# Output projection: twelve sums of weight quarters on GpSimd instead of VectorE

## The chip, the cores and the metric

The kernel runs on one core of a Trainium2 chip. The metric is the device time of one execution in microseconds (us), as the median of several runs; smaller is better.

## The reference

A cross-attention layer is followed by a sparse feed-forward layer. `x` is 16 batches of 100 tokens by 1,024; the change lies in the last line of the attention, the output projection:

```
out = einsum('bhgqk,bkhd->bqhgd', attn, v)
out = out.reshape(b, q_len, N_HEADS * HEAD_DIM)    # 32 heads of 128
return out @ Wo                                    # Wo is 4096 x 1024
...
x = x + attention(layernorm(x), ctx, ...)
x = x + ffn(layernorm(x), ...)
```

All inputs and results are float32. With 1,600 tokens the projection is a product of 1,600 x 4,096 by 4,096 x 1,024.

## The kernel before, in words

The stages run one after another, each as a block of programs for the engines: keys and values, queries, attention, **output projection** (`project_out`), second norm, hidden layer, down projection. A stage ends when all its engines have ended.

**How a product is made.** Every float32 matrix is cut into a high part (written by ScalarE, a rounded copy) and a low part (written by VectorE: the value minus its high part), and TensorE makes three products of parts for one product of matrices. Two-by-two blocks are multiplied with seven block products instead of eight, so sums and differences of blocks are made ahead: of the left side (`sum_left`, for each unit) and of the weights (`sum_w`, once for each part).

**Tiling.** The 4,096 rows of `Wo` are taken in four parts of 1,024 (`WO_PARTS = 4`). In each part the 1,600 tokens are taken in seven units (`WO_UNITS = 7`): unit x = 1 is a tail of 64 tokens, the six others ("pairs") are 256 tokens each. `where(u)` gives the part and x of unit u. A pair unit has seven block products i = 0 to 6, each of 12 matmuls of 128x512 (L2472). The results of the first three parts are added to x in DRAM by accumulating DMAs that GpSimd issues (`send`, L2429); the last part stores the final sum (L2431).

**The order in a pair unit**, written out by hand for each engine as loops over u and i. VectorE waits for product i, then does what `evacuate(u, i)` says, then prepares operands for the products to come (`low_then_sums`). The lines that matter here:

- `evacuate`, i = 1: `u2` = bank B + `s1`. i = 4: `s1` = bank B + `s1`, then tile `c22` = bank D + `s1`. i = 5: tile `c21`. i = 6: tile `c12` (all L2677). ScalarE takes `c11` after i = 2 (L2555) and the copy `s1` after i = 0 (L2563).
- `low_then_sums(n)`: the low part of operand n (L2614: wo_l), and at four places the left sums `sum_left` 0 and 1 (L2652, L2655: wo_sf), 2 (L2657: wo_raw), 3 (L2661: wo_sf). Operands lie in a ring of five, so an operand is made about five products ahead of its use.
- TensorE waits before product 6 for `c22`, because product 6 is added on top of bank D, which `c22` has to read first; before product 4 it waits for `u2`, before product 2 for `s1`:

```
if i == 4:
    pe.wait_ge(by_dve, dve_at[u, "u2"])
if i == 6:
    pe.wait_ge(by_dve, dve_at[u, "c22a" if last_part else "c22"])
```

- `sum_w(part, n)`, n = 0 to 3: the four differences of weight quarters for a part, each 128 partitions x 2,048 float32, in place in the quarters' buffers in SBUF (L2640; the trace calls them `shared`). For parts 1 to 3 they are made during the part before, at these (x, i), after the evacuation and the operands of that product:

```
if part + 1 < WO_PARTS and (x, i) in ((3, 3), (4, 0), (4, 3), (5, 0)):
    sum_w(part + 1, ((3, 3), (4, 0), (4, 3), (5, 0)).index((x, i)))
```

- The new part's weights then go into the operand slots in units x = 6 and x = 0 (`high_w`, ScalarE, L2551, and `low_w`, VectorE, L2624), and SyncE loads the second version of two quarters in x = 6 (`load_w`).

GpSimd does nothing else in this stage than issue the stores of each unit, in the order of the tiles `c11`, `c22`, `c21`, `c12` (k = 0, 3, 2, 1), each when its tile is ready.

Of the kernel before, what the change touches and what calls it, by code (L numbers as in the profile page):

```python
# [5 lines left out]
ALU = mybir.AluOpType  # L6
# [2162 lines left out]
WO_PARTS, WO_UNITS = 4, 7  # L2169
# [3 lines left out]
def wo_stores(k, u):  # L2173

    part, x = divmod(u, WO_UNITS)
    return WO_STORES[k] * part + (x if k < 2 or x < 2 else x - 1)
# [10 lines left out]
def load_wo_quarter(engine, wo, part, rows, cols, to, landed):  # L2187

    view = wo.rearrange("(q i k p) (j n) -> q i j p k n", q=WO_PARTS, i=2, p=P, j=2)
    engine.dma_start(to, view[part, rows, cols]).then_inc(landed, 16)  # L2190


def load_wo_left(engine, left, part, lo, n, to, landed):

    view = left.rearrange("(q k) d t -> q d k t", q=WO_PARTS)
    engine.dma_start(to[:, :, :n], view[part][:, :, lo:lo + n]).then_inc(landed, 16)


def project_out(nc, sem, left, left_stored, rows, weights, out, xa, raw0, x_landed, raw_landed, x1_started, stored,
# [11 lines left out]


    heads, _, tokens = left.shape
    per = heads // WO_PARTS
    half, cols = per // 2, 512
# [6 lines left out]
    def where(u):  # L2222

        part, x = divmod(u, WO_UNITS)
        return part, x

    def is_tail(u):
        return u % WO_UNITS == 1

    def first_tile(u):  # L2230
        x = u % WO_UNITS
        return lone if x == 1 else 2 * (x if x == 0 else x - 1)

    def height(u):
        return tail if is_tail(u) else P
# [13 lines left out]
    def done(u, i):  # L2249

        return product0[u] + i + 1
# [38 lines left out]
    w_high, w_low, t_made = sem("wo_w_high"), sem("wo_w_low"), sem("wo_t_made")  # L2290
# [5 lines left out]
    def filled(engine, u, name):  # L2296

        if (u, name) in act_at:
            engine.wait_ge(by_act, act_at[u, name])
        else:  # L2300
            engine.wait_ge(by_dve, dve_at[u, name])
# [7 lines left out]
    def refilled(part, k):  # L2309

        return 12 + 7 * (part - 1) + k + 1

    def refill_at(u, i):

        part, x = where(u)
        if x == WO_UNITS - 1 and part + 1 < WO_PARTS:
            return part + 1, REFILL_AT.get(i)
        if x == 0 and part:
            return part, REFILL_AT.get(7 + i)
        return part, None  # L2320

    def landed_at(x, part, second=False):

        if x in (0, 2):
            return 16 * (2 * part + 1 if second or part == 0 else 2 * part)
        return 16 * (part + 1 if x in (1, 3) else part)

    with ExitStack() as mem:
# [10 lines left out]
        X = [xa[:, i * half * cols:(i + 1) * half * cols].rearrange("p (k n) -> p k n", k=half) for i in range(4)]  # L2339
# [22 lines left out]
        def at_tile(u, k):  # L2362
            i, j = divmod(k, 2)
            lo = (first_tile(u) + i) * P
            return out[lo:lo + height(u), j * cols:(j + 1) * cols]

        @block.sync
        def _(sp):
            def load_raw(u):
                if u >= 2:  # L2370

                    sp.wait_ge(l_low, op0[u - 2] + n_ops[u - 2])
                part = where(u)[0]
                lo, n = first_tile(u) * P, height(u) * (1 if is_tail(u) else 2)
                b = (lo + n - 1) // rows
                G = WO_PARTS * b + part
                sp.wait_ge(left_stored[G % 2], 16 * (2 + G // 2))
                load_wo_left(sp, left, part, lo, n, raw[u % 2], raw_landed[u % 2])

            def load_w(x, part, i, j):  # L2380
                load_wo_quarter(sp, weights, part, i, j, X[x], x_landed[x])

            def load_partial(u, k):
                sp.wait_ge(stored[k], 16 * wo_stores(k, u))
                before = [count_at[e] for e in count_events if e[0] < u and e[1] == k]
                if before:
                    sp.wait_ge(counted, before[-1])
                sp.dma_start(o[:height(u), k, :], at_tile(u, k)).then_inc(partial[k], 16)

            load_raw(1)  # L2390
            sp.wait_ge(l_low, 4)
            load_raw(2)
            for u in range(NU):
                part, x = where(u)
                last_part = part == WO_PARTS - 1
                for i in range(n_products[u]):
                    if last_part and i == 0:
                        for k in (0, 1) if is_tail(u) else (0, 3, 2):
                            load_partial(u, k)
                    if i == 1 and 3 <= u + 2 < NU:  # L2400
                        load_raw(u + 2)
                    if last_part and not is_tail(u) and i == 2:
                        load_partial(u, 1)
                    if x == 2 and i == 2 and not last_part:
                        if part:
                            sp.wait_ge(w_low, refilled(part, 6))
                        else:
                            sp.wait_ge(w_low, T3_LOW)
                        load_w(1, part + 1, 0, 0)
                        load_w(0, part + 1, 0, 1)  # L2410
                        load_w(2, part + 1, 1, 1)
                        load_w(3, part + 1, 1, 0)
                        load_w(4, part + 1, 0, 0)
                    if x == WO_UNITS - 1 and i == 2 and not last_part:
                        sp.wait_ge(w_low, refilled(part + 1, 1))
                        load_w(2, part + 1, 1, 0)
                    if x == WO_UNITS - 1 and i == 4 and not last_part:
                        sp.wait_ge(w_low, refilled(part + 1, 2))
                        load_w(0, part + 1, 1, 1)
                    if u == NU - 1 and i == 3:  # L2420
                        sp.wait_ge(w_low, refilled(part, 6))
                        ahead(sp)

        @block.gpsimd
        def _(pool):
            def send(u, k):
                filled(pool, u, TILE_OF[k])
                if where(u)[0] < WO_PARTS - 1:
                    pool.dma_start(at_tile(u, k), o[:height(u), k, :], accum_op=ALU.add).then_inc(stored[k], 16)  # L2429
                else:  # L2430
                    pool.dma_start(at_tile(u, k), o[:height(u), k, :]).then_inc(stored[k], 16)  # L2431

            pool.wait_ge(x1_started, 16)
            for u in range(NU):
                if u == 0:
                    order = (0, 2, 1, 3)
                elif is_tail(u):
                    order = (1, 0)
                else:
                    order = (0, 3, 2, 1)  # L2440
                for k in order:
                    send(u, k)
                if u == WO_UNITS * (WO_PARTS - 1) + 1:
                    pool.wait_ge(w_low, refilled(WO_PARTS - 1, 6))
                    beside(pool)
# [165 lines left out]
        def _(dve):  # L2611
# [13 lines left out]

            def sum_w(part, n):

                if part:
                    for x in ((0, 1), (2,), (3,), ())[n]:
                        dve.wait_ge(x_landed[x], landed_at(x, part))  # L2630
                elif n == 0:
                    dve.wait_ge(w_low, PLAIN_W[1, 1])
                elif n == 1:
                    dve.wait_ge(w_low, PLAIN_W[3, 1])
                if n in (1, 2):
                    dve.wait_ge(t_made, 4 * part + n)
                if n == 3:
                    dve.wait_ge(t_made, 4 * part + 2)
                to, a, b = ((0, 0, 1), (2, 2, 0), (3, 3, 2), (1, 2, 1))[n]
                dve.tensor_tensor(X[to], X[a], X[b], ALU.subtract).then_inc(t_made, 1)  # L2640
# [136 lines left out]
            for u in range(2, NU):  # L2777
                part, x = where(u)
                for i in range(n_products[u]):
                    dve.wait_ge(prod, done(u, i))  # L2780
                    if is_tail(u):
                        evacuate_tail(u, i)
                    else:
                        evacuate(u, i)
                    for n in prepared[product0[u] + i]:
                        low_then_sums(n)
                    to, k = refill_at(u, i)
                    if k is not None:
                        low_w(*REFILL[k], refilled(to, k))
                    if part + 1 < WO_PARTS and (x, i) in ((3, 3), (4, 0), (4, 3), (5, 0)):  # L2790
                        sum_w(part + 1, ((3, 3), (4, 0), (4, 3), (5, 0)).index((x, i)))


class Ahead:
# [426 lines left out]
```

## Time and profile before

| what | value |
|---|---|
| median of three runs | 3427.14 us |
| lowest and highest run | 3423.37 and 3428.53 us |
| the profiled execution's own time | 3421.36 us |
| its span in the trace | 3419.2 us |
| TensorE busy | 96% |
| VectorE busy | 72% |
| ScalarE busy | 47% |
| GpSimd busy | 32% |

The busy share is that of the whole span. Busy time says little by itself: an engine may be idle or late without harm as long as nobody waits for it. In the timelines a row is a run of like instructions with its start and length in us; the bracket at its end tells how long its engine sat idle before it and which work ended that idle time. In the names, PE is TensorE, PEld its weight load, DVE VectorE, ACT ScalarE, POOL GpSimd and SP SyncE; a q behind the name is the engine's queue.

### The profile page before, as it was taken

Reading aid. Unit: us, or ns where it says so; the run is one execution under the profiler, and the core shown is the slowest. Engines: PE = TensorE matmul, PEld = TensorE weight load, DVE = VectorE, ACT = ScalarE, POOL = GpSimd, SP = SyncE. Lnnn points to the kernel's source line nnn. Section 1 sums busy time; section 2 is a strip of 40 time slices with the busy share of each in tenths; the row PEclk is TensorE's granted clock in tenths of the full one; section 3 lists DMA queues with packets and bytes.
Section 4 is the critical chain, followed back from the end, with each engine's and each line's share of the span. In section 5 each row is a group of like instructions: output and inputs, shape, how many; then the busy total and the mean of one; then the engine's idle time right before and its main releaser. Section 6 shows DMA issues by size and latency. Waiting matters only on the chain. (4 is left out here: it accounts for less than half of the span.)

```text
span 3419.2 us, 51424 instructions
## 1 busy us (share of the span) xinstructions
PE 3291.1 (96%) x17962; PEld 2934.9 (86%) x17962; DVE 2451.1 (72%) x4042; ACT 1617.3 (47%) x3353; POOL 1105.5 (32%) x1299
## 2 busy tenths in 40 slices
PE   8999999899999899999999899999969999999998
PEld 7888888799999899999999777777769999977877
DVE  6555566766866577777777676667757999978776
ACT  5333344434433477777777533323257666621120
POOL 0000000000000377777777311112122555446554
PEclk9999999999999999999999999999989999999999
DMA  4333333464444344434443466565635888899888
GB/s 145 104 108 99 99 97 102 130 179 125 110 127 120 113 113 115 112 93 113 118 113 91 133 160 154 136 170 149 160 128 205 288 286 285 286 331 346 293 292 300
DMA packets 425492, 566.43 MB, mean 166 GB/s; under 512 B 168724, under 2 KB 291092, under 8 KB 425140
## 3 DMA queue, kind: packets, MB, share of 16 engines
q1 hardware_dynamic: 362356, 351.33, 34.1%
q0 software_dynamic: 61840, 210.14, 19.9%
q8 instruction: 126, 2.06, 0.3%
q10 hardware_dynamic: 1072, 2.10, 0.2%
q14 instruction: 98, 0.80, 0.1%
HBM read 430.64 MB, written 139.40 MB: 167 GB/s over the span
## 5 line engine op out<-in xcount | busy, mean ns | idle before, releaser
L2472 PE MATMUL wo_bank<-wo_w,wo_l 128*128 128x512 f32 (+1 forms) x2124 | 493.1, 394 | 21.3 <-DVE wo_out L2677 21.3
L2472 PEld LDWEIGHTS wo_bank<-wo_w,wo_l 128*128 128x128 f32 (+1 forms) x2124 | 392.7, 185 | 121.5 <-issue 26.4
L322 PE MATMUL kv_bank<-kv_wo,operands 128*128 128x512 f32 x2016 | 477.9, 393 | 2.5 <-ACT kv_scratch L434 2.5
L844 PE MATMUL pr_bank<-pr_xo,operands 128*128 128x400 f32 x2304 | 433.9, 348 | 19.8 <-DVE pr_u L971 10.1
L322 PEld LDWEIGHTS kv_bank<-kv_wo,operands 128*128 128x128 f32 x2016 | 375.7, 188 | 79.1 <-issue 2.9
L844 PEld LDWEIGHTS pr_bank<-pr_xo,operands 128*128 128x128 f32 x2304 | 423.9, 190 | 22.7 <-issue 12.9
L1911 PE MATMUL hid_acc<-x1t,hid_w 128*128 128x304 f32 x2688 | 401.3, 306 | 9.5 <-DVE hid_w L2027 9.3
L1911 PEld LDWEIGHTS hid_acc<-x1t,hid_w 128*128 128x128 f32 x2688 | 383.3, 191 | 11.9 <-DVE hid_w L2027 6.3
L3046 PE MATMUL w_acc<-w_w,w_l 128*128 128x512 f32 (+1 forms) x1680 | 384.3, 391 | 5.2 <-DVE w_l L2995 5.2
L3046 PEld LDWEIGHTS w_acc<-w_w,w_l 128*128 128x128 f32 (+1 forms) x1680 | 308.2, 184 | 80.9 <-DVE w_l L2995 5.2
L27 PE MATMUL scores<-kt,q_parts 128*128 128x462 f32 x1152 | 336.2, 400 | 2.1 <-ACT probs L1402 1.7
L1273 POOL TENSOR_SCALAR probs<-probs,inverse 128x461 f32<-128x461 f32 x400 | 263.5, 659 | 207.3 <-DVE inverse L1440 169.9
L1402 ACT ACTIVATE probs<-scores,negmax 128x461 f32<-128x461 f32 x400 | 258.2, 646 | 38.4 <-DVE negmax L1433 37.2
L1723 POOL DMA_INDIRECT shared<-in_L_ffn_w2t_dram,idx x160 | 218.2, 1364 | 172.3 <-DVE total L1738 121.0
L1983 ACT ACTIVATE hid_equal<-gate,hid_top 128x64 bf16<-128x64 f32 x728 | 234.1, 734 | 83.5 <-DVE hid_top L2036 83.5
L1433 DVE TENSOR_REDUCE negmax<-scores 128x1 f32<-128x461 f32 x400 | 251.3, 628 | 22.8 <-PE scores L1310 22.7
L1326 PE MATMUL turned<-ident,probs 128*128 128x128 f32 x1600 | 239.9, 272 | 1.5 <-POOL probs L1273 1.5
L1738 DVE SCALAR_TENSOR_TENSOR total<-shared,value,total 128x1024 f32<-128x1024 f32 x160 | 201.4, 1282 | 46.5 <-DMA shared<-in_L_ffn_w2t_dram,idx 46.0
L1326 PEld LDWEIGHTS turned<-ident,probs 128*128 128x128 f32 x1600 | 201.8, 142 | 20.7 <-POOL probs L1273 2.6
L27 PEld LDWEIGHTS scores<-kt,q_parts 128*128 128x128 f32 x1152 | 188.3, 190 | 11.1 <-ACT probs L1402 2.7
L1444 DVE TENSOR_TENSOR pt_first<-turned,pt_first 128x512 fp32r<-128x512 f32 x192 | 132.2, 689 | 84.6 <-ACT pt_first L1396 83.5
L2429 POOL DMA_DIRECT2D x_scratch<-wo_out x78 | 67.3, 867 | 356.1 <-DVE wo_out L2677 175.4
(262 smaller groups left out, 5449.8 us busy)
## 6 DMA issues: line engine op xcount, KB each, us to landing
pair_raw<-in_L_xattn_Wq_dram SPq DMA_DIRECT2D x64, 512.0 KB, 6.0
q_scratch<-pr_out SPq DMA_DIRECT2D x128, 200.0 KB, 2.4
o_scratch<-o_stage SPq DMA_DIRECT2D x64, 400.0 KB, 3.4
q_raw<-q_scratch SPq DMA_DIRECT2D x64, 384.0 KB, 3.1
wo_raw<-o_scratch SPq DMA_DIRECT2D x24, 1024.0 KB, 5.7
x_scratch<-wo_out POOLq DMA_DIRECT2D x96, 256.0 KB, 4.5
stage<-in_ctx_dram SPq DMA_DIRECT2D x45, 512.0 KB, 4.0
shared<-in_L_xattn_Wo_dram SPq DMA_DIRECT2D x22, 1024.0 KB, 10.4
```

What stands on the lines that cost most here:

```text
L27: last = pe.matmul(out, left(a, c), right(b, c), start=(c == 0 and (a, b) == PAIRS[0]), stop=(c == chunks - 1 and (a, b) == PAIRS[-1]))
L322: last = pe.matmul(bank[:, BANK[i], :], so[:, i, a, c, :], wo[i][:, e, c, :], start=(not opened and c == 0 and (a, e) == PAIRS[0]), stop=( ...
L844: last = pe.matmul(bank[:, BANK[i], :width], wo[:, i, a, c, :], xo[i][:, e, c, :], start=(not opened and c == 0 and (a, e) == PAIRS[0]), s ...
L1273: pool.tensor_scalar(probs[:, I % RB, :kv], probs[:, I % RB, :kv], inverse[:, I % RB:I % RB + 1], 1.0, ALU.mult, ALU.mult).then_inc(scaled, 1)
L1326: last = pe.transpose(turned[:n, j % TB, k, :], probs[:, j % RB, at:at + n], ident[:, :])
L1402: act.activation(probs[:, I % RB, :kv], scores[:, I % SB, :kv], ACT.Exp, bias=negmax[:, I % RB:I % RB + 1], accum_out=total[:, I % RB:I % ...
L1433: dve.tensor_reduce(negmax[:, I % RB:I % RB + 1], scores[:, I % SB, :kv], AX.X, ALU.max, negate=True).then_inc(s_max, 1)
L1723: return pool.indirect_dma_start(row[:, :], None, (self.w1 if kind == "in" else self.w2t)[:, :], bass.IndirectOffsetOnAxis(self.idx[:, s, ...
L1911: pe.matmul(acc[:, t, :width], w[p][:, a, c, :], x1t[:, b, c, t * width:(t + 1) * width], start=(c == 0 and (a, b) == PAIRS[0]), stop=False)
L1983: last = act.activation(equal[x_half][:, x % pair, :, at + x // pair], values[:, x, :], ACT.Sign, bias=top[:, a * per + x:a * per + x + 1])
L2472: last = pe.matmul(acc(u, b, height(u)), operand(n, a)[:, c, :], w[:, slot, e, c, :], start=(opens and c == 0 and (a, e) == PAIRS[0]), sto ...
L3046: last = pe.matmul(acc[:heights[t], n % AB, h * cols:(h + 1) * cols], l[u % LB][:, a, k, :heights[t]], w[:, b, c % slots_w, h * cols:(h + ...
```

## The change

For parts 1 to 3 the sums of weight quarters are taken out of VectorE's program and put into GpSimd's. There each sum stands behind the store of one tile: sum 0 behind the store of `c22` in unit x = 3, sum 1 behind that of `c11` in x = 4, sum 2 behind that of `c21` in x = 4, sum 3 behind that of `c11` in x = 5. The four sums of part 0 stay on VectorE. SyncE gets one wait more, for the fourth sum, before it loads a quarter's second version in x = 6.

```
@@ SyncE
                     if x == WO_UNITS - 1 and i == 2 and not last_part:
+                        sp.wait_ge(t_made, 4 * (part + 2))
                         sp.wait_ge(w_low, refilled(part + 1, 1))
                         load_w(2, part + 1, 1, 0)
@@ GpSimd
+            def sum_w(part, n):
+
+                for x in ((0, 1), (2,), (3,), ())[n]:
+                    pool.wait_ge(x_landed[x], landed_at(x, part))
+                if n:
+                    pool.wait_ge(t_made, 4 * part + (2 if n == 3 else n))
+                to, a, b = ((0, 0, 1), (2, 2, 0), (3, 3, 2), (1, 2, 1))[n]
+                pool.tensor_tensor(X[to], X[a], X[b], ALU.subtract).then_inc(t_made, 1)
...
                 for k in order:
                     send(u, k)
+                    part, x = where(u)
+                    if part + 1 < WO_PARTS and (x, k) in ((3, 3), (4, 0), (4, 2), (5, 0)):
+                        sum_w(part + 1, ((3, 3), (4, 0), (4, 2), (5, 0)).index((x, k)))
@@ VectorE
             def sum_w(part, n):
 
-                if part:
-                    for x in ((0, 1), (2,), (3,), ())[n]:
-                        dve.wait_ge(x_landed[x], landed_at(x, part))
-                elif n == 0:
+                if n == 0:
                     dve.wait_ge(w_low, PLAIN_W[1, 1])
...
                     if k is not None:
                         low_w(*REFILL[k], refilled(to, k))
-                    if part + 1 < WO_PARTS and (x, i) in ((3, 3), (4, 0), (4, 3), (5, 0)):
-                        sum_w(part + 1, ((3, 3), (4, 0), (4, 3), (5, 0)).index((x, i)))
```

VectorE's program in unit 3 of the first part, from the end of its work for product 3 to the tile c21 of product 5, before the change (L2640 is a sum of weight quarters, 128x2048; L2677 are the evacuations; the others make operands):

```order
2561 L2657 TENSOR_TENSOR wo_raw<-wo_raw 128x4x128
2562 L2640 TENSOR_TENSOR shared<-shared 128x2048
2563 L2677 TENSOR_TENSOR wo_s<-wo_bank,wo_s 128x512
2564 L2677 TENSOR_TENSOR wo_out<-wo_bank,wo_s 128x512
2565 L2614 TENSOR_TENSOR wo_l<-wo_raw,wo_l 128x512
```

With the change the same stretch reads:

```order
2561 L2667 TENSOR_TENSOR wo_raw<-wo_raw 128x4x128
2562 L2687 TENSOR_TENSOR wo_s<-wo_bank,wo_s 128x512
2563 L2687 TENSOR_TENSOR wo_out<-wo_bank,wo_s 128x512
2564 L2627 TENSOR_TENSOR wo_l<-wo_raw,wo_l 128x512
2565 L2687 TENSOR_TENSOR wo_out<-wo_bank,wo_s 128x512
```

The sum of 2,048 columns ahead of the two adds of product 4 (`s1`, then the tile `c22`) is gone, and nothing has taken its place on VectorE.

GpSimd's program for units 3, 4 and the first store of 5 in the first part, with the change (L2430 is the store of a tile, L2441 a sum; before the change the same stretch holds the stores alone, in the same order):

```order
747 L2430 DMA x_scratch<-wo_out 128x512 [waits wo_by_act]
748 L2430 DMA x_scratch<-wo_out 128x512 [waits wo_by_dve]
749 L2441 TENSOR_TENSOR shared<-shared 128x2048 [waits wo_x_landed1,wo_x_landed0]
750 L2430 DMA x_scratch<-wo_out 128x512 [waits wo_by_dve] x2
751 L2430 DMA x_scratch<-wo_out 128x512 [waits wo_by_act]
752 L2441 TENSOR_TENSOR shared<-shared 128x2048 [waits wo_t_made,wo_x_landed2]
753 L2430 DMA x_scratch<-wo_out 128x512 [waits wo_by_dve] x2
754 L2441 TENSOR_TENSOR shared<-shared 128x2048 [waits wo_t_made,wo_x_landed3]
755 L2430 DMA x_scratch<-wo_out 128x512 [waits wo_by_dve]
756 L2430 DMA x_scratch<-wo_out 128x512 [waits wo_by_act]
757 L2441 TENSOR_TENSOR shared<-shared 128x2048 [waits wo_t_made]
```

Each sum now stands between two stores of GpSimd's queue, and the stores behind it are issued after it.

## Rows read from the trace of the kernel before

**Rows 1.** Page: busy time of each engine; TensorE's matmuls of the output projection.

```profile
PE 3291.1 (96%) x17962; PEld 2934.9 (86%) x17962; DVE 2451.1 (72%) x4042; ACT 1617.3 (47%) x3353; POOL 1105.5 (32%) x1299
...
L2472 PE MATMUL wo_bank<-wo_w,wo_l 128*128 128x512 f32 (+1 forms) x2124 | 493.1, 394 | 21.3 <-DVE wo_out L2677 21.3
```

**Rows 2.** Timeline of TensorE in the output projection: start, us, work, idle before.

```profile
2014.23 19.32 PE L2472 MATMUL wo_bank<-wo_w,wo_l 128*128 128x512 f32 x84 [1.00 <-DVE wo_out L2677]
2034.56 38.35 PE L2472 MATMUL wo_bank<-wo_w,wo_l 128*128 128x512 f32 x168 [1.01 <-DVE wo_out L2677]
...
2303.77 38.36 PE L2472 MATMUL wo_bank<-wo_w,wo_l 128*128 128x512 f32 x168 [1.00 <-DVE wo_out L2677]
```

**Rows 3.** Timeline of GpSimd: the store of c11 in units 3, 4, 5, 6.

```profile
2006.00 0.86 POOL L2429 DMA_DIRECT2D x_scratch<-wo_out  x1 [7.21 <-ACT wo_out L2555]
...
2026.32 0.86 POOL L2429 DMA_DIRECT2D x_scratch<-wo_out  x1 [7.20 <-ACT wo_out L2555]
...
2046.64 0.86 POOL L2429 DMA_DIRECT2D x_scratch<-wo_out  x1 [7.20 <-ACT wo_out L2555]
...
2065.68 0.86 POOL L2429 DMA_DIRECT2D x_scratch<-wo_out  x1 [7.20 <-ACT wo_out L2555]
```

**Rows 4.** Timeline of VectorE: sum 0 and the tile c22 in unit 3.

```profile
2010.40 2.29 DVE L2640 TENSOR_TENSOR shared<-shared 128x2048 f32<-128x2048 f32 x1
2012.61 0.68 DVE L2677 TENSOR_TENSOR wo_s<-wo_bank,wo_s 128x512 f32<-128x512 f32 x1
2013.39 0.69 DVE L2677 TENSOR_TENSOR wo_out<-wo_bank,wo_s 128x512 f32<-128x512 f32 x1
```

**Rows 5.** Timeline of VectorE: unit 5 from product 1 to the next unit's product 0.

```profile
2044.34 0.68 DVE L2677 TENSOR_TENSOR wo_u<-wo_bank,wo_s 128x512 f32<-128x512 f32 x1
...
2046.97 0.69 DVE L2614 TENSOR_TENSOR wo_l<-wo_raw,wo_l 128x512 fp32r<-128x512 f32 x1 [1.35 <-ACT wo_l L2530]
2047.58 0.69 DVE L2652 TENSOR_TENSOR wo_sf<-wo_raw 128x512 f32<-128x512 f32 x1
2048.30 0.69 DVE L2655 TENSOR_TENSOR wo_sf<-wo_sf,wo_raw 128x512 f32<-128x512 f32 x1
2049.84 0.69 DVE L2614 TENSOR_TENSOR wo_l<-wo_sf,wo_l 128x512 fp32r<-128x512 f32 x1 [0.85 <-ACT wo_l L2530]
2050.44 0.68 DVE L2657 TENSOR_TENSOR wo_raw<-wo_raw 128x512 f32<-128x512 f32 x1
2051.19 0.69 DVE L2677 TENSOR_TENSOR wo_s<-wo_bank,wo_s 128x512 f32<-128x512 f32 x1
2051.98 0.69 DVE L2677 TENSOR_TENSOR wo_out<-wo_bank,wo_s 128x512 f32<-128x512 f32 x1
...
2053.91 0.69 DVE L2677 TENSOR_TENSOR wo_out<-wo_bank,wo_s 128x512 f32<-128x512 f32 x1 [0.63 <-PE wo_bank L2472]
2054.62 0.69 DVE L2614 TENSOR_TENSOR wo_l<-wo_sf,wo_l 128x512 fp32r<-128x512 f32 x1
...
2060.57 0.69 DVE L2614 TENSOR_TENSOR wo_l<-wo_raw,wo_l 128x512 fp32r<-128x512 f32 x1 [2.53 <-ACT wo_l L2530]
```

**Rows 6.** Groups by line and shape on GpSimd: one input, and sums of two inputs.

```profile
L1232 POOL TENSOR_TENSOR q_parts<-q_raw,q_parts 128x384 fp32r<-128x384 f32 x128 | 130.2, 1018 | 0.0
...
L1228 POOL TENSOR_SCALAR q_parts<-q_raw 128x384 fp32r<-128x384 f32 x128 | 63.8, 515 | 0.8 <-DMA q_raw<-q_scratch 0.8
L1250 POOL TENSOR_TENSOR v<-v_raw,v 128x512 fp32r<-128x512 f32 x48 | 61.8, 1291 | 1.1 <-ACT v L1382 1.1
```

**Rows 7.** Timeline of SyncE: the loads of quarters in unit 6.

```profile
2068.03 7.18 SPq L2190 DMA_DIRECT2D shared<-in_L_xattn_Wo_dram  x2
```

**Rows 8.** Line L1422 of VectorE in the attention: ns of one, least, median, most.

```profile
L1422 DVE TENSOR_TENSOR kt<-kb,kt x62: 636/639/641, 1157.7 to 1870.8; 128x461 fp32r<-128x461 f32 x62
```

**Rows 9.** Timelines of GpSimd and VectorE in the last part: a write-only instruction.

```profile
2384.75 3.12 POOL L1464 MEMSET shared<- 128x3584 f32 x1
...
2385.11 0.69 DVE L2614 TENSOR_TENSOR wo_l<-wo_raw,wo_l 128x512 fp32r<-128x512 f32 x1 [0.77 <-ACT wo_l L2530]
```

## The prediction

> **What bounds the kernel now.** I read the busy times first, then TensorE's timeline through the output projection, and then the two engines that the change touches. TensorE is busy for 96% of the span [rows 1], so only what TensorE waits for can cost time. In this stage its matmuls waited 21.3 us in all, every time for VectorE [rows 1]. TensorE's timeline shows where. Six of the 13 waits are 1.00 or 1.01 us, two in each of the first three parts, each ahead of the last block product (i = 6) of units x = 3 and x = 4 (the first two and the last of the six stand in [rows 2]). The other seven belong to units x = 6 and 0, where the weights are refilled, and to the last part; the change moves nothing there.
>
> Why these six: product 6 waits for the tile c22. In unit 3 VectorE starts a weight sum of 2.29 us at 2010.40, and behind it come the two adds that end in c22 at 2014.08; TensorE goes on at 2014.23 [rows 2, 4]. In unit 5, with no sum at this place, c22 is done at 2052.67, and product 5 ends only about 2053.85 (VectorE's next add, 2053.91, waited for it) [rows 5]. So c22 has 1.2 us of slack without a sum, and a sum takes more than that away.
>
> The full price of one such wait is read from the store of c11, which marks the same point in each unit. Unit 3 to 4 takes 20.32 us, 4 to 5 20.32, and 5 to 6, without the wait, 19.04 [rows 3]. One wait therefore lengthens its unit by 1.28 us: 1.00 of idle time, and 0.28 in which the array fills again.
>
> **The change, part by part.**
>
> *Off VectorE.* Twelve sums of 2.29 us [rows 4] make 27.5 us of VectorE's time, but only the sums at (3, 3) and (4, 3) stand ahead of c22. Without them the six waits go: 6 x 1.28 = 7.7 us gained. What is late next in that place? Nothing before product 5 itself, by the 1.2 us of unit 5. The sums at (4, 0) and (5, 0) delay u2: with a sum ahead of it u2 is done at 2045.02, and product 4, which needs it, starts when product 3 ends, two intervals of 2.72 us (a seventh of 19.04) before 2053.85, at 2048.4 [rows 5]. That has 3.4 us of slack, so taking these sums away gives nothing.
>
> *Onto GpSimd.* The sum has no row there. Its sums of two inputs take 1,018 ns for 384 columns and 1,291 ns for 512 [rows 6]: 2.13 ns a column above a base of 200 ns, hence 200 + 2,048 x 2.13 = 4.6 us (an estimate). GpSimd's queue is empty enough: it sat 7.2 us idle before the stores shown [rows 3]. Stores queued behind a sum go out up to 4.6 us late; a tile's buffer is written again one unit, 19 us, later, so that costs nothing. The fourth sum ends by 2046.64 + 0.87 + 4.6 = 2052.1, or by 2054 if it has to wait, and SyncE's load behind its new wait is issued at 2068.03 [rows 3, 7]: 14 us of cover. ScalarE reads the sums in unit 6, after 2060. The first-part sums are untouched.
>
> *Beside VectorE.* Here is the cost that decides, and the trace of before does not show it: a GpSimd instruction that reads SBUF for 4.6 us beside VectorE instructions that read both inputs from SBUF. That is what most of VectorE's work in the stage does (wo_l, wo_sf, wo_raw; the L2677 adds read one input from PSUM). Two rows come near, one from each side. In the attention, where GpSimd reads SBUF much of the time, VectorE's L1422 takes 636 to 641 ns 62 times, but one of its inputs (kb) is in PSUM [rows 8]. In the last part VectorE's wo_l, both inputs in SBUF, keeps its 0.69 us beside a GpSimd instruction of 3.12 us, but that one is a memset that reads nothing [rows 9]. So the price lies between nothing and a wait of VectorE for the whole sum. A gain beyond the six waits is excluded, since no other of TensorE's waits loses its cause.
>
> The full wait, in the times of unit 5 [rows 3, 5]: the c11 store is issued from 2046.64 to 2047.5, then sum 3 (in unit 4: sum 1) is ready. (a) It gets its turn when the wo_l of 2046.97 ends, at 2047.66, and runs to 2052.2. The two wo_sf then start at 2052.2 instead of 2047.58, 4.6 us late; c22, 5.1 us behind them, is done at 2057.3 and product 6 starts 3.45 us after 2053.85; with 0.28 for the refill, 3.7. (b) It slips in only after the pair of wo_sf, at 2049.0, and runs to 2053.6. The wo_l of 2049.84 is then 3.8 us late, c22 is done at 2056.4, and the wait is 2.6 + 0.28 = 2.9. I take the middle, 3.3 us, at six places (sum 1 and sum 3 of three parts): 19.8 us, with ends 17 and 22.
>
> Sums 0 and 2 stand behind c22 and c21 and cost nothing even so. In the same times sum 0 would run from 2053.9 to 2058.5 and sum 2 from about 2055.9 to 2060.5. VectorE's two-input work waits behind them, but TensorE needs it only from the next unit's product 3 on (2053.85 + 4 x 2.72 = 2064.7), and by 2061.8 VectorE has caught up, because it idles 2.53 us ahead of the wo_l of 2060.57 [rows 5].
>
> Sum for the full wait: 19.8 - 7.7 = **+12** us (ends 17 - 7.7 = +9 and 22 - 7.7 = +14.5); for no contact at all: **-7.7** us. I take the full wait. The rows do not force it: both near rows show no disturbance, and each lacks one of the two conditions. Two things lean that way. First, a small part of the wait is enough: the slack of 1.2 us is soon used, and a delay of c22 of 2.2 us (1.0 of idle beyond the slack, 0.28 of refill) already pays back the whole gain, against 3.8 to 4.6 us in the full wait. Second, GpSimd pays for a second input: 384 columns take 515 ns with one and 1,018 ns with two [rows 6], while VectorE takes 0.69 us for 512 with two [rows 5]. GpSimd's inputs seem to come one after the other by one way in, which would then be held for the length of the sum.
>
> A rule speaks on this by itself. The Trainium skill, "SBUF — State Buffer", section "Who interferes with whom", says that VectorE's second SBUF input comes through a read interface shared with GpSimd, and of the shared pair: "Whoever issues first gets the shared pair for the whole instruction; the other **fully blocks** (not throttle)"; a GpSimd instruction that only writes is excepted. By that rule the time is the one forecast here, without it the one 20 us lower. The memset row agrees with its exception; no row of before shows its main case.
>
> **Against the runs.** The sum stands on the profiled execution: 3421.4 + 12 = 3433.4 us. That execution is 5.8 us below the median of the runs, whose spread is 5.2. Set on the median: 3427.1 + 12 = **3439 us**.
>
> **The rivals.**
>
> 1. *No contact: faster.* VectorE's two-input instructions run beside the sum at their 0.69 us. Then the six waits go and nothing comes: 3427.1 - 7.7 = 3419.4 us. For it: both near rows [rows 8, 9]. Against it: neither has both conditions. It decides in the place of the sums at (4, 0) and (5, 0): as long as c22 comes less than 1.2 us late there, this is the time.
> 2. *Partial slowing.* Both engines go on, with VectorE's two-input work at half speed during a sum. From 2047.58 to about 2052 the two wo_sf, wo_l and wo_raw then lose about 2.3 us, c22 is 1.1 us past its slack, and the wait is some 1.3 us with the refill: 6 x 1.3 = 7.8 against 7.7 gained, 3427 us. Against it: VectorE's instructions show hardly any spread in this trace (636 to 641 ns over 62) [rows 8], so engines here seem either to miss each other or to hold each other off whole.
> 3. *The gain was never there*, because c22 would be late for another reason. Unit 5 speaks against it: without a sum at that place TensorE does not wait [rows 3, 5]. I count it into the second rival, with the same time.
>
> **How the numbers follow.** Full wait 0.58, partial or nothing gained 0.17, no contact 0.25. The predicted time is the first, 3439 us; its own range is 3434 to 3444 (ends +9 and +14.5, widened by 2 us below for the spread of the runs and by 2.4 above). Leaving out "no contact" would leave out 0.25, more than 2 in 10, so the range goes down to 3419.4 less 2.4: 3417 to 3444. A measurement of this kernel can tell about 0.2%, 6.9 us, from no change. The full wait is beyond that with 0.92 (+9 at its lower end): 0.53, and partial slowing adds 0.03 for a heavier one: slower 0.56. No contact gives -7.7, just past the bound, so faster with 0.6: 0.15, and 0.02 from partial slowing: faster 0.17. The rest, 0.27, is the same.
>
> **What would show it.** Right: the six waits of 1.00 us ahead of product 6 in unit 3 are gone, while TensorE waits some 2.6 to 3.5 us ahead of product 6 in units 4 and 5 of the first three parts; in VectorE's timeline the wo_sf or wo_l behind the c11 store of units 4 and 5 starts only when GpSimd's sum has ended, or shows a duration of several us; GpSimd's sums take about 4.6 us; the units of x = 4 and 5 last 22 to 23 us and unit 3 19.04. Wrong: VectorE's wo_sf at 0.69 us on time beside a running sum, and units of 19.04 us throughout (rival 1); or VectorE's rows at about 1.4 us beside a sum (rival 2). A sum of far more than 4.6 us, or a TensorE wait in unit 6 for a weight quarter, would show a price that I put at nothing.

## The result, and the profile after

The changed kernel takes 3455.77 us (median of 4 runs, 3453.88 to 3458.78) against 3426.36 us before, 29.4 us more: a ratio of 1.0086, interval 1.0070 to 1.0102. Slower was forecast, by 12 us; the time lies above the stated range.

The page of the changed kernel, engines and TensorE's matmuls of the output projection (they answer to [rows 1]):

```profile
PE 3304.6 (96%) x17962; PEld 2944.2 (85%) x17962; DVE 2481.3 (72%) x4030; ACT 1616.5 (47%) x3353; POOL 1163.7 (34%) x1311
...
L2485 PE MATMUL wo_bank<-wo_w,wo_l 128*128 128x512 f32 (+1 forms) x2124 | 504.3, 400 | 38.1 <-DVE wo_out L2687 38.1
```

The same 2,124 matmuls wait 38.1 us for VectorE instead of 21.3, and are busy for 504.3 us instead of 493.1: 16.8 + 11.2 = 28.0 us. The two profiled executions differ by 32.5 us; 4.3 of the rest stand ahead of these matmuls (they start at 1971.00 instead of 1966.67), in work that the change leaves alone. VectorE lost twelve sums of 2.29 us and is yet 30.2 us *busier*. TensorE's timeline, first part (answers to [rows 2]):

```profile
1971.00 65.60 PE L2485 MATMUL wo_bank<-wo_w,wo_l 128*64 128x512 f32 x288
2040.43 20.67 PE L2485 MATMUL wo_bank<-wo_w,wo_l 128*128 128x512 f32 x84 [3.83 <-DVE wo_out L2687]
2064.95 21.98 PE L2485 MATMUL wo_bank<-wo_w,wo_l 128*128 128x512 f32 x84 [3.85 <-DVE wo_out L2687]
```

The wait in unit 3 is gone (65.60 us without one); ahead of product 6 of units 4 and 5 stand waits of 3.83 and 3.85. The other two parts repeat the pattern. And 84 matmuls take 20.67 and 21.98 us where they took 19.32 behind a wait of 1.00 [rows 2].

VectorE in unit 4, from the wo_l behind product 2 to c22, and under it GpSimd's store and sum at the same time (answers to [rows 5] and [rows 3]):

```profile
2029.70 5.72 DVE L2627 TENSOR_TENSOR wo_l<-wo_raw,wo_l 128x512 fp32r<-128x512 f32 x1 [2.53 <-ACT wo_l L2543]
2035.35 0.68 DVE L2662 TENSOR_TENSOR wo_sf<-wo_raw 128x512 f32<-128x512 f32 x1
2036.06 0.69 DVE L2665 TENSOR_TENSOR wo_sf<-wo_sf,wo_raw 128x512 f32<-128x512 f32 x1
2037.60 0.69 DVE L2627 TENSOR_TENSOR wo_l<-wo_sf,wo_l 128x512 fp32r<-128x512 f32 x1 [0.85 <-ACT wo_l L2543]
2038.21 0.68 DVE L2667 TENSOR_TENSOR wo_raw<-wo_raw 128x512 f32<-128x512 f32 x1
2038.81 0.68 DVE L2687 TENSOR_TENSOR wo_s<-wo_bank,wo_s 128x512 f32<-128x512 f32 x1
2039.60 0.69 DVE L2687 TENSOR_TENSOR wo_out<-wo_bank,wo_s 128x512 f32<-128x512 f32 x1
```

```profile
2029.37 0.87 POOL L2430 DMA_DIRECT2D x_scratch<-wo_out  x1 [4.29 <-ACT wo_out L2568]
2029.94 4.93 POOL L2441 TENSOR_TENSOR shared<-shared 128x2048 f32<-128x2048 f32 x1
```

One wo_l of 0.69 us lasts 5.72 and ends 0.55 us after GpSimd's sum. Everything to c22 (2040.29) follows in its usual rhythm, and TensorE goes on at 2040.43. The same stands beside each of the twelve sums: one VectorE instruction of 4.39 to 5.83 us, which otherwise takes 0.69.

Granted clock behind the waits: windows of the changed kernel (columns: us, busy time and count of PE, PEld, DVE, ACT, POOL; then PEclk, DMA share, GB/s):

```profile
2040.40:2045.00 4.60, 4.57 (x14) 3.71 (x15) 4.60 (x4) 0.13 (x1) 4.10 (x3) 0.68 0.70 88
2065.00:2070.00 5.00, 5.00 (x12) 3.94 (x13) 2.20 (x4) 0.00 (x0) 1.75 (x2) 0.50 0.73 96
2184.30:2189.00 4.70, 4.68 (x11) 3.73 (x12) 4.70 (x4) 0.00 (x0) 4.21 (x3) 0.50 0.72 98
```

and windows of the kernel before, behind a wait of 1.00 us in unit 3 and behind one of 3.45 us in unit 6:

```profile
2014.20:2019.00 4.80, 4.77 (x21) 3.98 (x22) 3.67 (x6) 0.64 (x1) 2.46 (x3) 1.00 0.70 97
2076.30:2080.00 3.70, 3.64 (x10) 2.92 (x11) 3.70 (x5) 0.38 (x1) 1.73 (x2) 0.58 1.01 309
```

A granted clock of 0.50 is the lower of TensorE's levels, 1.2 instead of 2.4 GHz: 12 matmuls in 5.0 us, where behind the wait of 1.00 us 21 ran in 4.8. All six new waits are followed by such a stretch (0.50 to 0.68), the six old ones were not (1.00 behind each). Behind the second new wait (2065 to 2070) GpSimd runs no sum, only two stores (1.75 us), and the clock is 0.50 all the same.

### The profile page after: what moved, and what is told of

Its sections match the earlier page's. It is cut to its first block and busy times, and to the rows that moved or that the text cites. A ratio compares the mean times of both kernels' runs of the same rounds, so it can differ in the third digit from the quotient of the medians.

```text
span 3452.1 us, 51427 instructions
## 1 busy us (share of the span) xinstructions
PE 3304.6 (96%) x17962; PEld 2944.2 (85%) x17962; DVE 2481.3 (72%) x4030; ACT 1616.5 (47%) x3353; POOL 1163.7 (34%) x1311
## 3 DMA queue, kind: packets, MB, share of 16 engines
q0 software_dynamic: 61840, 210.14, 19.8%
## 5 line engine op out<-in xcount | busy, mean ns | idle before, releaser
L2485 PE MATMUL wo_bank<-wo_w,wo_l 128*128 128x512 f32 (+1 forms) x2124 | 504.3, 400 | 38.1 <-DVE wo_out L2687 38.1
L2485 PEld LDWEIGHTS wo_bank<-wo_w,wo_l 128*128 128x128 f32 (+1 forms) x2124 | 400.9, 189 | 141.3 <-issue 43.2
```

Source lines behind the costliest of these rows:

```text
L2485: last = pe.matmul(acc(u, b, height(u)), operand(n, a)[:, c, :], w[:, slot, e, c, :], start=(opens and c == 0 and (a, e) == PAIRS[0]), sto ...
```

## The experiments

Each was timed against the kernel before on the same chip.

**Half on GpSimd: sums 0 and 2.** Sums 1 and 3 return to VectorE at their old places. (The lists of places, shortened; the waits of one sum for another follow them.)

```
- GpSimd: (x, k) in ((3, 3), (4, 0), (4, 2), (5, 0))
+ GpSimd: (x, k) in ((3, 3), (), (4, 2), ())
+ VectorE: (x, i) in ((), (4, 0), (), (5, 0))
```

> Sums 0 and 2 on GpSimd (behind c22 in unit 3, behind c21 in unit 4), sums 1 and 3 on VectorE where they were before. Theory (a sum on GpSimd holds VectorE's two-input SBUF instructions off for its whole length, and costs only where that makes c22 late): c22 is never late, the six waits of 1.0 us go and none comes, 3426.4 - 6 x 1.28 = 3418.7 us; VectorE's wo_l or wo_sf behind c22 and c21 still shows some 4 to 6 us. Rival (each sum on GpSimd costs about the same wherever it stands: 29.4 + 7.7 = 37.1 us over twelve, 3.1 each): 3426.4 - 7.7 + 6 x 3.1 = 3437 us.

Measured: 3418.16 us against 3428.46, ratio 0.9976 (0.9966 to 0.9987): faster than either kernel. TensorE's first row and VectorE's two longest instructions in units 3 and 4:

```profile
1984.68 88.33 PE L2485 MATMUL wo_bank<-wo_w,wo_l 128*128 128x512 f32 x389
```

```profile
2016.65 4.39 DVE L2627 TENSOR_TENSOR wo_l<-wo_sf,wo_l 128x512 fp32r<-128x512 f32 x1
...
2036.29 5.72 DVE L2674 TENSOR_TENSOR wo_sf<-wo_raw,wo_sf 128x512 f32<-128x512 f32 x1
```

VectorE is held as long as in the change, but behind c22; TensorE runs 88 us without a wait, and none of the six waits is left in the other two parts either. Holding costs by its place.

**The other half: sums 1 and 3 on GpSimd**, 0 and 2 on VectorE at their old places. The two lists of places change roles.

> The other half: sums 1 and 3 on GpSimd (behind c11 in units 4 and 5), sums 0 and 2 on VectorE at their old places. Theory: all the cost of the change and none of its gain, 3455.8 + 7.7 = 3463.5 us, with waits of 1.0 us in unit 3, of 3.8 us or more in units 4 and 5. Rival (each sum costs the same): 3426.4 + 6 x 3.1 = 3445 us.

Measured: 3464.76 us, ratio 1.0110 (1.0092 to 1.0128), as the theory has it and 20 us above the rival. The two halves are not alike. In unit 4 the two delays add up (sum 1 on GpSimd holds, then sum 2 on VectorE stands ahead of c22), to a wait of 6.02 us:

```profile
2043.09 20.93 PE L2485 MATMUL wo_bank<-wo_w,wo_l 128*128 128x512 f32 x84 [6.02 <-DVE wo_out L2690]
```

**All on GpSimd, other places**: behind c22 and c12 of units 3 and 4.

```
- (x, k) in ((3, 3), (4, 0), (4, 2), (5, 0))
+ (x, k) in ((3, 3), (3, 1), (4, 3), (4, 1))
```

> All four sums of a part on GpSimd, but none between c11 and c22: behind c22 and c12 of units 3 and 4. Theory: the same holding off, but TensorE never waits for it, 3426.4 - 7.7 = 3418.7 us, up to 2 us more if the sums behind c12 reach into the next unit's wo_l after product 2 (they should end 0.7 us after it would have begun, inside c22's slack of 1.2 us). Rival (cost belongs to the sums on GpSimd and to the late stores): 3455.8 us as in the change.

Measured: 3428.69 us, ratio 1.0000 (0.9989 to 1.0011): 27 us below the change, 10 above the theory's figure. TensorE's timeline of the first part:

```profile
2035.59 13.85 PE L2485 MATMUL wo_bank<-wo_w,wo_l 128*128 128x512 f32 x60 [0.36 <-DVE wo_out L2687]
2050.11 5.70 PE L2485 MATMUL wo_bank<-wo_w,wo_l 128*128 128x512 f32 x24 [0.67 <-DVE wo_u L2687]
2056.18 19.31 PE L2485 MATMUL wo_bank<-wo_w,wo_l 128*128 128x512 f32 x84 [0.37 <-DVE wo_out L2687]
```

The sums behind c12 reach further than I allowed: past the slack of c22, and once of u2 (in the third part twice). Three short waits in the first part, three in the second and four in the third come to 4.8 us, and 10 x 0.28 us of refill to 2.8 more. Against the kernel before in the same runs, 3428.46 - 7.7 = 3420.8, 7.9 us are missing; the 7.6 us account for them. The late stores cost nothing that can be seen.

**All on VectorE, other places**: sums 0 and 2 behind product 6 instead of product 3.

```
- (x, i) in ((3, 3), (4, 0), (4, 3), (5, 0))
+ (x, i) in ((3, 6), (4, 0), (4, 6), (5, 0))
```

> All sums on VectorE as before, only sums 0 and 2 moved from behind product 3 to behind product 6 of the same unit, where VectorE sits idle for 2.5 us. Theory (the gain is that of the place, not of less work on VectorE): the six waits of 1.0 us go, 3418.7 us. Rival (VectorE has to be relieved for the gain): 3426.4 us.

Measured: 3420.75 us against 3428.46, ratio 0.9985 (0.9974 to 0.9996). TensorE's first row:

```profile
1984.83 84.48 PE L2472 MATMUL wo_bank<-wo_w,wo_l 128*128 128x512 f32 x372
```

The six waits are gone with VectorE's work unchanged: the gain is there without GpSimd. Its interval and that of the half on GpSimd overlap; which of the two is better stays open.

**Halves of sums 1 and 3 on GpSimd**: the first half behind c11, the second behind c22.

```
+ at = slice(2 * h, 2 * h + 2)
...
+ pool.tensor_tensor(X[to][:, at, :], X[a][:, at, :], X[b][:, at, :],
+                    ALU.subtract).then_inc(t_made if h else t_half, 1)
...
+ step = {(3, 3): (0,), (4, 0): (1, 0), (4, 3): (1, 1), (4, 2): (2,), (5, 0): (3, 0), (5, 3): (3, 1)}
```

> As the change, but sums 1 and 3 are cut into halves of 1,024 columns: the first half behind c11, the second behind c22 of the same unit. Half a sum is about 2.5 us. Theory (the time after a wait, in which TensorE's clock is at its lower level, comes with the length of the wait): c22 is 2.6 us late, less 1.2 of slack: six waits of some 1.4 us, clock granted at 1.00 after them as after the waits of 1.0 us before, 6 x (1.4 + 0.28) - 7.7 = +2.4, 3429 us. Rival (the slow running belongs to GpSimd's sums beside TensorE, not to the wait): 11 us more, 3440 us, with a granted clock of about 0.6 behind these waits too.

Measured: 3433.28 us against 3426.91, ratio 1.0015 (1.0003 to 1.0026), about 5 us more. Five of the six waits are 1.62 to 1.64 us, 0.2 longer than expected, and one is 1.02: 9.2 + 6 x 0.28 - 7.7 = 3.2, inside the interval (1 to 9 us). The 4.5 us behind the first two:

```profile
2034.50:2039.00 4.50, 4.47 (x20) 3.71 (x21) 4.50 (x4) 0.63 (x1) 4.32 (x4) 1.00 0.45 58
...
2055.50:2060.00 4.50, 4.50 (x20) 3.75 (x21) 4.50 (x4) 0.63 (x1) 4.16 (x3) 1.00 0.47 58
```

GpSimd is busy for over 4 us of each of these stretches, with sums for about 3.5 and 2.7 us and with stores, and TensorE keeps its full clock. So GpSimd's work is not what lowers it.

**Pairs of sums on VectorE, GpSimd without any**: 0 and 1 behind product 3 of unit 3, 2 and 3 behind product 3 of unit 4.

```
+ if part + 1 < WO_PARTS and (x, i) in ((3, 3), (4, 3)):
+     sum_w(part + 1, 2 * (x - 3))
+     sum_w(part + 1, 2 * (x - 3) + 1)
```

> All sums on VectorE, GpSimd without any; sums 0 and 1 both behind product 3 of unit 3, sums 2 and 3 both behind product 3 of unit 4. c22 is then 4.4 us later than without sums: six waits of about 3.2 us. Theory (a wait of this length is followed by TensorE's lower clock, whoever causes it): 6 x (3.2 + 0.28 + 1.9) - 7.7 = +24.6, 3451 us, granted clock about 0.6 in the 4 us behind each wait. Rival (it belongs to GpSimd's sums): 6 x 3.5 - 7.7 = +13, 3439 us, clock at 1.00 behind the waits.

Measured: 3449.29 us against 3426.91, ratio 1.0061 (1.0042 to 1.0079). The waits are 3.40 and 3.21 us in each part. Behind the first and the second:

```profile
2020.20:2025.00 4.80, 4.76 (x21) 4.00 (x22) 3.67 (x6) 0.64 (x1) 2.49 (x3) 1.00 0.70 94
2042.70:2047.00 4.30, 4.26 (x12) 3.48 (x13) 2.29 (x4) 0.00 (x0) 1.73 (x2) 0.63 0.68 80
```

Four of the six waits are followed by the lower clock, two (of 3.40 us, in the first and third of the three parts) are not. A wait that VectorE alone causes brings it just as well; that each such wait brings it was too simple. (In the half on GpSimd, too, one of unit 6's waits of 3.44 us is followed by 84 matmuls in 19.29 us, at 1.00.) What tells these waits apart stays open. Expected were 1.9 us for each; the stretches behind the six waits grew by 6.1 us in all (179.1 against 173.0), about 1.5 for each of the four.

**The disputed cost by itself.**

> Not the reference's computation: only twelve VectorE instructions of 128x512 at a time beside one GpSimd instruction of 128x2048, which starts after the second. In turn: VectorE difference of two SBUF inputs beside GpSimd difference (two inputs), copy (one input), memset (none); then VectorE difference with one input in PSUM and VectorE maximum of one SBUF input, each beside the GpSimd difference. Theory (a GpSimd instruction that reads SBUF holds off a VectorE instruction with two SBUF inputs until it has ended): one VectorE instruction of about 5 us in the first stretch, one of about 2.5 us in the second, all 0.69 us in the third, fourth and fifth. Rival (any GpSimd instruction slows any VectorE instruction): the third to fifth are slowed too. Rival (the two share the way in): six or so instructions of 1.4 us instead of one of 5 us.

Instructions of VectorE by line: nanoseconds least/median/most (L74 in the stretches beside GpSimd's difference, copy and memset; L76 with PSUM; L78 the maximum; the windows do not end with the stretches, so they count 10 and 14 instead of 12), and GpSimd's differences beside L74, L76 and L78 (L50):

```profile
L74 DVE TENSOR_TENSOR vd<-va,vb x10: 691/692/4866, 8.0 to 18.7; 128x512 f32<-128x512 f32 x10
...
L74 DVE TENSOR_TENSOR vd<-va,vb x14: 691/692/2259, 18.7 to 29.8; 128x512 f32<-128x512 f32 x14
...
L74 DVE TENSOR_TENSOR vd<-va,vb x14: 691/693/693, 29.8 to 39.3; 128x512 f32<-128x512 f32 x14
...
L76 DVE TENSOR_TENSOR vd<-vps,vb x12: 691/691/692, 40.1 to 48.1; 128x512 f32<-128x512 f32 x12
...
L78 DVE TENSOR_REDUCE vsmall<-va x12: 686/686/687, 48.9 to 56.8; 128x1 f32<-128x512 f32 x12
...
L50 POOL TENSOR_TENSOR gd<-ga,gb x3: 4504/4512/4928, 9.6 to 50.3; 128x2048 f32<-128x2048 f32 x3
```

One instruction held whole beside a GpSimd instruction that reads two inputs (4.87 us) or one (2.26 us); none beside the memset, none with at most one SBUF input. Both rivals are out.

## Why the prediction was wrong

**Right:** which six waits go (none is left in unit 3, which lasts 19.04 us, and with sums 0 and 2 alone on GpSimd none in unit 4), that VectorE's instructions with two SBUF inputs are held whole (not slowed, not untouched), that it hurts behind c11 and not behind c22 or c21, and that queue, stores and loads cost nothing.

**Wrong: the size of one term, "the middle, 3.3 us, at six places ... 19.8 us".** The runs put 37.0 us in its place; units 4 and 5 of the first part last 24.5 and 25.8 us, where 22 to 23 were named.

- *Its idle part was 3.0 us and is 3.84*: six waits come to 23.0 us instead of 18, 5 more. I let the wo_l at the start of the sum finish first. It was held too: in unit 4 c22 comes 4.9 us late (10.92 us behind the start of c11's store, where unit 5 of before took 6.03), not 4.6 or 3.8. And TensorE starts 0.14 us after c22, which my sum left out: 4.9 + 0.14 - 1.2 = 3.84. The sum itself takes 4.93 us, not 4.6; in the side-by-side run it takes 4.93 beside VectorE's two SBUF inputs and 4.49 to 4.51 otherwise. That it waits some 0.4 us in its turn is the likely reading; no row shows it.
- *Its other part, 0.28 us "for the refill", is 2.3*: the six stretches of 84 matmuls behind the new waits take 128.2 us, 14.0 more than six times 19.04, instead of 1.7. I took the refill from waits of 1.00 us and used it for waits over three times as long; what the chip does in these 0.28 us no run shows, it is a remainder. The trace of before had the nearer rows: behind unit 6's waits of 3.45 us the granted clock is 0.50 to 0.62 and 84 matmuls take 20.7 to 21.9 us, not 19.3:

```profile
2076.36 20.74 PE L2472 MATMUL wo_bank<-wo_w,wo_l 128*128 128x512 f32 x84 [3.45 <-DVE wo_out L2677]
...
2210.37 21.92 PE L2472 MATMUL wo_bank<-wo_w,wo_l 128*128 128x512 f32 x84 [3.44 <-DVE wo_out L2677]
...
2345.57 20.89 PE L2472 MATMUL wo_bank<-wo_w,wo_l 128*128 128x512 f32 x84 [3.45 <-DVE wo_out L2677]
```

Together 37.0 - 7.7 = 29.3 us. Unit 6's own three stretches came out 1.0 us shorter than before, which leaves 28.2, against 28.0 in the traces' matmuls and 29.4 between the medians. With the before trace's own price behind a wait of that length (2.1 us above 19.04, the mean of the three rows), the sum would have been 6 x (3.0 + 2.1) - 7.7 = +23, outside the range as well, but only a fifth short of what was measured.

**The rule.** The Trainium skill, "SBUF — State Buffer", section "Who interferes with whom", is borne out in its main case, which no row of before showed: two SBUF inputs are held by GpSimd's read (5.72 us), one is not (691 ns), and a write-only instruction holds nothing (693 ns). Which of the two engines came first cannot be read from the starts of their rows (see the last section).

## What to carry to other kernels

Before moving work from VectorE to GpSimd, count the SBUF inputs on both sides: the moved instruction may hold VectorE longer than it occupied it (here 3.7 to 5.1 us a sum instead of 2.29). What matters is then which VectorE result stands right behind it, and for whom; here the same four sums behind other tiles' stores turned +29 us into nothing, and two of them there, with the other two left on VectorE, won 10 us between the medians. Most of that needs no second engine: two sums moved to another place on VectorE won 8. Price a wait of TensorE by rows of waits of the same length, with the matmuls that follow it, not by the shortest wait at hand.

## What was not expected of the hardware

The start of a row does not tell who is held. In unit 4 wo_l's row begins 0.24 us before the sum's and it is held all the same. In the side-by-side run an instruction whose row began 0.12 us before GpSimd's went through in 0.69 us, and the next one was held.
